# A graph network on one core: weighing and first residual on VectorE, mean and own part added up by TensorE in PSUM, rows of scale and shift read from PSUM

## The edit

In stage 0 `residual` moves from GpSimd to VectorE, the rows gamma and beta are copied once to PSUM and read there, one PSUM buffer of the transposes goes to hold them, and the engines' orders are rearranged. In the middle attention stages `weigh` moves from GpSimd to VectorE; the sums are divided into a tile `mean` and the own rows are multiplied by own weight over divisor into `z`; TensorE transposes both by products with the identity that add up in PSUM; the third layer's bias is put into PSUM by a product of a row of ones with the bias row. Other stages read their rows of gamma and beta from PSUM.

```diff
 # stage 0
-            psT = [pb(f"psT{i}", [P, TS * P], c) for i in range(2)]
+            psT = pb("psT", [P, TS * P], c)
+            psR = pb("psR0", [P, 2, D], c)
+            gammarow, betarow = psR[:, 0, :], psR[:, 1, :]
...
-                        nc.gpsimd.tensor_tensor(rest[s.par][:, :, :], own[s.par][:, :, :], spread(rows["L0_gnn_beta"], U), ALU.add).then_inc(s_rest, 1)
...
+                        v.tensor_tensor(rest[s.par][:, :, :], own[s.par][:, :, :], spread(betarow, U), ALU.add).then_inc(s_rest, 1)
...
-                        wait(pe, s_ev, s.n * 3 + q - 1)
+                        wait(pe, s_ev, s.n * 3 + q)
...
-                        v.tensor_tensor(zs, zs, spread(rows["L0_gnn_gamma"], U), ALU.mult).then_inc(s_scaled, 1)
+                        v.tensor_tensor(zs, zs, spread(gammarow, U), ALU.mult).then_inc(s_scaled, 1)
 # two stages of the second block, the last attention stages: likewise gammarow, betarow
...
 # middle attention stages
-                        unrolled(pool, [(weigh, 2), (lead_sums, 1), (add_bias, -1)] if k_ == 1 else [(weigh, 2), (lead_sums, 1)])
+                        unrolled(pool, [(lead_sums, 1)])
...
                         def product(s):
+                            wait(pe, s_ev, s.n)
                             pe.wait_ge(s_avg, s.n + 1)
-                            wait(pe, s_ev, s.n)
+                            pe.wait_ge(s_self, s.n + 1)
                             for j in range(TS):
-                                m = t.transpose(psT[:, j * P:(j + 1) * P], z[s.par][:, j, :], ident[:, :])
+                                t.matmul(psT[:, j * P:(j + 1) * P], mean[s.par][:, j, :], ident[:, :], start=True, stop=False)
+                                m = t.matmul(psT[:, j * P:(j + 1) * P], z[s.par][:, j, :], ident[:, :], start=False, stop=True)
...
-                                m = t.matmul(psG[s.par][:, j // 2, j % 2 * TW:(j % 2 + 1) * TW], xT[:, j * P:(j + 1) * P], wgat[:, k_ + 1, :], start=True, stop=True)
+                                ps = psG[s.par][:, j // 2, j % 2 * TW:(j % 2 + 1) * TW]
+                                if k_ == 1:
+                                    t.matmul(ps, ones[0:1, :], b2row[0:1, :], start=True, stop=False)
+                                m = t.matmul(ps, xT[:, j * P:(j + 1) * P], wgat[:, k_ + 1, :], start=k_ == 0, stop=True)
...
-                        turn = [(own_share, 0), (scan(0), 1), (divisor, 0), (add_sums, 0), (scan(1), 1), (inverse, 0), (scan(2), 1), (average, 0), (scan(3), 1)]
-                        pipelined(dve, [*turn, (own_scores, -1)])
+                        pipelined(dve, [(divisor, 0), (scan(0), 1), (inverse, 0), (scan(1), 1), (average, 0), (own_weight, 0), (scan(2), 1), (own_part, 0),
+                                        (scan(3), 1), (weigh, 2), (own_scores, -1)])
```

More of the change, by code:

```diff
@@ L927, in store @@
                         sp.dma_start(slot_rows(X1, s.n), res[s.par][:, 0:TS, :]).then_inc(stored[s.par], 16)
-                    pipelined(sp, [(load, 1), (keep, 1), (store, -3)], ends=3)
+                    pipelined(sp, [(load, 2), (store, -2), (keep, 2)], ends=3)
                     for i in range(2):
@@ L974, in lead_sums @@
                             gather(pool, cap[:, :], AS, leadslot[:, 0:1], s_lead, last_slot)
-                    unrolled(pool, [(residual, -1), (fetch_own, 1), (lead_sums, 1), (place_records, 2), (fetch, 3)], ends=3)
+                    unrolled(pool, [(place_records, -1), (fetch, 3), (fetch_own, 1), (lead_sums, 1)], ends=3)
                     for i in range(2):
@@ L1026, in transposes @@
                         for j in range(TS):
-                            m = t.transpose(psT[(s.par + q) % 2][:, j * P:(j + 1) * P], own[s.par][:, g * TS + j, :], ident[:, :])
+                            m = t.transpose(psT[:, j * P:(j + 1) * P], own[s.par][:, g * TS + j, :], ident[:, :])
                         m.then_inc(s_tr, 1)
@@ L1040, in turns @@
                         return lambda s: transposes(s, q)
-                    pipelined(pe, [(products(1), 0), (edges(0), 2), (messages(2), 1), (products(2), 0), (edges(1), 2), (turns(1), 1), (messages(3), 1),
-                                   (messages(0), 2), (edges(2), 2), (products(0), 1), (turns(2), 1), (messages(1), 2), (edges(3), 2), (turns(0), 2)], ends=3)
+                    pipelined(pe, [(messages(2), 1), (edges(0), 2), (turns(0), 1), (products(2), 0), (products(0), 1), (messages(3), 1), (turns(1), 1), (edges(1), 2),
+                                   (messages(0), 2), (edges(2), 2), (turns(2), 1), (messages(1), 2), (products(1), 1), (edges(3), 2)], ends=3)
                 @block.scalar
@@ L1063, in part @@
                             wait(act, s_out, u - 2)
-                            sc.copy(xT[:, q, :], psT[(s.par + q) % 2][:, :]).then_inc(s_ev, 1)
+                            sc.copy(xT[:, q, :], psT[:, :]).then_inc(s_ev, 1)
                         return part
@@ L1113, in _ @@
                     v.memset(acc[:, :, :], 0.0).then_inc(s_set, 1)
+                    v.tensor_copy(gammarow, rows["L0_gnn_gamma"][:, :]).then_inc(s_set, 1)
+                    v.tensor_copy(betarow, rows["L0_gnn_beta"][:, :]).then_inc(s_set, 1)
                     v.tensor_copy(rec[:, :, 4], gidx[:, 0:EPP]).then_inc(s_rows, 1)
-                    dve.wait_ge(s_set, 1)
+                    dve.wait_ge(s_set, 3)
                     dve.wait_ge(s_iota, 1)
@@ L1184, in first_stats, with residual @@
                         stats(ch1, 0, y[s.par], s_var1)
+                    def residual(s):
+                        for k in range(TS):
+                            slot_rows_moved(dve, s, k)
+                        nodes_loaded(dve, s)
+                        wait(dve, s_added, free(s, 1))
+                        v.tensor_tensor(rest[s.par][:, :, :], own[s.par][:, :, :], spread(betarow, U), ALU.add).then_inc(s_rest, 1)
                     def scale(s):
@@ L1200, in second_stats @@
                         stats(ch2, 1, z[s.par], s_var2)
-                    pipelined(dve, [(masks(2), 2), (scan(3), 1), (second_stats, -2), (masks(3), 2), (add_bias(0), 1), (scan(0), 2), (masks(0), 3),
-                                    (factors(ch2b, 1, s_std2, s_norm2, s_res), -2), (scale, -1), (scan(1), 2), (add_bias(1), 1), (add_rest, -1), (masks(1), 3),
-                                    (first_stats, 0), (add_bias(2), 1), (scan(2), 2), (factors(ch1b, 0, s_std1, s_norm1, s_app1), 0), (add_messages, 1)], ends=3)
+                    pipelined(dve, [(masks(2), 2), (second_stats, -2), (masks(3), 2), (scan(0), 2), (first_stats, 0), (masks(0), 3),
+                                    (factors(ch2b, 1, s_std2, s_norm2, s_res), -2), (add_bias(0), 1), (scan(1), 2), (factors(ch1b, 0, s_std1, s_norm1, s_app1), 0),
+                                    (add_bias(1), 1), (masks(1), 3), (scale, -1), (scan(2), 2), (add_bias(2), 1), (add_rest, -1), (add_messages, 1), (residual, 1),
+                                    (scan(3), 2)], ends=3)
             edges_gathered()
@@ L1326, in gnn_kernel @@
                 psO = [[pb(pre + f"psO{i}_{q}", [P, TS, D], c) for q in range(NQ)] for i in range(2)]
+                psR = pb(pre + "psR", [P, 2, D], c) if k_ else None
+                gammarow, betarow = (psR[:, 0, :], psR[:, 1, :]) if k_ else (rows["L1_gnn_gamma0"], rows["L1_gnn_beta0"])
                 loaded = names(pre, c, "own_loaded0", "own_loaded1")
@@ L1513, in _ @@
                         dve.wait_ge(s_set, 1)
+                        if k_:
+                            v.tensor_copy(gammarow, rows["L1_gnn_gamma1"][:, :]).then_inc(s_set, 1)
+                            v.tensor_copy(betarow, rows["L1_gnn_beta1"][:, :]).then_inc(s_set, 1)
+                            dve.wait_ge(s_set, 3)
                         ch1, ch1b, ch2, ch2b = Chain(dve, s_ch1, NT + 4 if k_ else 4), Chain(dve, s_ch1b, 1), Chain(dve, s_ch2, NT + 6), Chain(dve, s_ch2b, 1)
@@ L1577, in scale @@
                             dve.wait_ge(s_app1, s.n + 1)
-                            ch2.mark(v.tensor_tensor(z[s.par][:, :, :], z[s.par][:, :, :], spread(rows[f"L1_gnn_gamma{k_}"], NT), ALU.mult))
+                            ch2.mark(v.tensor_tensor(z[s.par][:, :, :], z[s.par][:, :, :], spread(gammarow, NT), ALU.mult))
                         def shift(s):
@@ L1582, in shift @@
                             dve.wait_ge(s_ch2, ch2.base + 1)
-                            ch2.link(v.tensor_tensor(zs, zs, spread(rows["L1_gnn_beta1"], NT), ALU.add))
+                            ch2.link(v.tensor_tensor(zs, zs, spread(betarow, NT), ALU.add))
                             dve.wait_ge(old_loaded[s.par], arrived(s))
@@ L1614, in gnn_kernel @@
                 sums = [sb(pre + f"sums{i}", [P, 2, TS, D], fp32, c) for i in range(2)] if LAST else None
-                psC = pb(pre + "psC", [P, D], c)
+                psCR = pb(pre + "psCR", [P, 3, D], c)
```

(34 more changed lines are left out.)

65 lines of the change are left out of this document (23 added, 42 removed).

## The computation

```python
def _L0_gnn_ref(h, edge_index, edge_type, W_self, b_self, W_rel, gamma, beta):
    out = h @ W_self.T + b_self
    for rid in range(8):
        w = (edge_type == rid)
        msgs = h[src] * w[:, None] @ W_rel[rid].T
        out = out + segment_sum(msgs, dst) / jnp.maximum(segment_sum(w, dst), 1.0)[:, None]
    x = relu(out)
    return layernorm(x) * gamma + beta
x = _layernorm(x + _L0_gnn_ref(x, ...))
...
def _gat_conv(x, src, dst, W, a_src, a_dst, b, concat):     # edges plus one self-loop for each node
    h = (x @ W).reshape(N, H, C)                            # H = 4, C = 32 (the third layer: 1, 128)
    e = leaky_relu((h * a_src).sum(-1)[src] + (h * a_dst).sum(-1)[dst], 0.2)
    p = exp(e - segment_max(e, dst)[dst])
    z = segment_sum(p, dst)
    alpha = p / (z[dst] + 1e-16)
    return segment_sum(h[src] * alpha[:, :, None], dst) + b
h = relu(_gat_conv(x, ..., W0, b0)); h = relu(_gat_conv(h, ..., W1, b1)); h = _gat_conv(h, ..., W2, b2)
x = _layernorm(x + layernorm(h) * gamma + beta)
```

## Baseline

| quantity | value |
|---|---|
| median of three runs | 6607.96 us (6604.67 to 6611.7) |
| the profiled execution's time, its span | 6597.53 us, 6595.6 us |
| mean granted TensorE clock | 0.741 |
| busy over the span: TensorE, VectorE, ScalarE, GpSimd | 60%, 73%, 52%, 60% |
| stage 0: first and last start of `residual` (50 turns) | 778.2 us, 1834.9 us |
| stage 0, 1300 to 1400 us: busy TensorE, VectorE, ScalarE, GpSimd | 85.8%, 94.2%, 75.8%, 81.1% |
| middle attention stage k_ = 0: sums cleared, tail of sums cleared | 5056.0 us, 5305.7 us |
| middle attention stage k_ = 1: the same | 5644.2 us, 5933.9 us |
| GpSimd's weighing there, 98 times: min, median, max | 1042, 1099, 1586 ns |
| GpSimd's bias there (k_ = 1), 50 times: min, median, max | 1262, 1265, 1372 ns |

### Its profile

The page is one execution under the profiler, slowest core; times in us unless marked ns, Lnnn a source line. Parts: engine busy times, 40 slices in busy tenths (PEclk is TensorE's granted clock), DMA queues, the critical chain, the costliest instruction groups (busy, mean ns, idle before and its releaser), DMA issues. The chain is left out here.

```text
span 6595.6 us, 91710 instructions
## 1 busy us (share of the span) xinstructions
PE 3932.2 (60%) x18682; PEld 2794.3 (42%) x18682; DVE 4832.1 (73%) x15281; ACT 3410.6 (52%) x8351; POOL 3986.8 (60%) x3584
## 2 busy tenths in 40 slices
PE   5877788888849976665443444266795610350076
PEld 2344566666636654443232222266794510340021
DVE  7788588999968766665756566488547777887797
ACT  0122377777768875554646344376542256126565
POOL 4774488888747767776777777300374057347556
PEclk9999999999969886665555555688897555555566
DMA  6100123232335554444566666699894555345453
GB/s 223 44 0 0 36 95 97 95 98 94 96 117 202 191 168 124 120 121 131 159 152 155 162 185 181 204 333 336 295 336 151 183 188 185 107 139 193 149 154 119
DMA packets 434809, 1008.72 MB, mean 153 GB/s; under 512 B 107516, under 2 KB 112639, under 8 KB 434620
## 3 DMA queue, kind: packets, MB, share of 16 engines
q1 hardware_dynamic: 322100, 853.19, 37.2%
q0 software_dynamic: 107712, 151.92, 10.4%
q10 hardware_dynamic: 4808, 1.72, 0.1%
HBM read 519.97 MB, written 493.43 MB: 154 GB/s over the span
## 5 line engine op out<-in xcount | busy, mean ns | idle before, releaser
L541 POOL DMA_INDIRECT xrow<-T,gidx x588 | 614.4, 1045 | 710.0 <-POOLq L564 508.8
L541 POOL DMA_INDIRECT r_X<-E,gidxb x392 | 427.9, 1092 | 151.0 <-issue 109.5
L1734 PE MATMUL r_psO<-bias_L_gnn_b_l,ones 1*128 1x512 f32 x200 | 203.4, 1117 | 434.6 <-ACT r_z L1772 434.6
L992 PE MATMUL psX<-mask,X 128*128 128x512 f32 x784 | 385.8, 615 | 96.3 <-DVE mask L1125 57.8
L1438 PE MATMUL r_psO<-bias_L_gnn_b_l,ones 1*128 1x512 f32 x400 | 275.4, 774 | 186.3 <-ACT r_xT L1467 186.3
L1005 PEld LDWEIGHTS psM<-wrel,eT 128*128 128x128 f32 x3136 | 366.4, 192 | 25.6 <-issue 25.6
L1005 PE MATMUL psM<-wrel,eT 128*128 128x128 f32 x3136 | 374.4, 275 | 0.0
L2251 PE MATMUL r_w_psX<-ownal,mside 128*128 128x4 f32 (+1 forms) x12 | 3.0, 352 | 580.0 <-PEq L564 580.0
L1056 ACT COPY eT<-psX 128x1024 f32<-128x1024 f32 x196 | 197.6, 1008 | 282.9 <-PE psM L1005 167.8
L1812 DVE SCALAR_TENSOR_TENSOR r_acc<-r_acc,sameb,r_X 128x128 f32<-128x128 f32 x588 | 207.3, 353 | 173.1 <-ACT r_X L1750 119.7
L1442 PE MATMUL r_psO<-wsage,r_xT 128*128 128x128 f32 x1600 | 331.1, 327 | 0.0
(11 more groups left out here) (441 smaller groups left out, 14406.3 us busy)
## 6 DMA issues: line engine op xcount, KB each, us to landing
T<-r_lin_out SPq DMA_DIRECT2D x100, 544.0 KB
AS<-r_acc SPq DMA_DIRECT2D x147, 256.0 KB, 2.9
T<-n_tout SPq DMA_DIRECT2D x50, 544.0 KB, 3.6
r_lin_nodes<-T SPq DMA_DIRECT2D x50, 544.0 KB
r_s_own<-T SPq DMA_DIRECT2D x100, 272.0 KB, 2.8
T<-r_s_tout SPq DMA_DIRECT2D x100, 272.0 KB, 2.1
r_fin_nodes<-T SPq DMA_DIRECT2D x50, 544.0 KB, 3.8
GS<-r_s_acc SPq DMA_DIRECT2D x98, 264.0 KB, 2.1
```

The source lines that it names most:

```text
L541: pool.indirect_dma_start(out=dst, out_offset=None, in_=table, in_offset=bass.IndirectOffsetOnAxis(ap=index, axis=0), bounds_check=last, o ...
L992: m = t.matmul(psX[:, half * 512:(half + 1) * 512], X[:, s.par * TS + k, :], mask[:, k % 2, half * 512:(half + 1) * 512], start=True, stop ...
L1734: t.matmul(psO[i % 2][q][:, :, :], ones[0:1, :], biases["L1_gnn_b_l1"][0:1, :, :], start=True, stop=False)
```

## A guess before measuring

The prediction took VectorE, busy about 94% of a turn, to bound stage 0, with TensorE second; stage 0, middle attention stages and rows in PSUM summed as 6608 - 85 - 20 - 25 = 6478 us, range 6385 to 6585.

## On the chip

Run time went up by 2.5%.

The changed kernel takes 6774.91 us (median of four runs, 6760.48 to 6795.93) against 6609.83 us before (four runs, 6604.67 to 6621.45). The ratio is 1.025, with a 95% interval from 1.0216 to 1.0284: slower by 165 us. The profiled execution has a span of 6758.8 us, 163.2 us more than the 6595.6 us of before.

The account below looks back on a forecast made before the run.

Parts of the forecast that it names:

- The clock decides ... I expect about 0.9.: Middle attention stages: TensorE's granted clock, 0.55 before, was expected near 0.9, giving turns of some 4.3 and 5.5 us.
- The strongest way to the other side: Middle attention stages: the clock stays at half, they take 870 us, and the kernel ends near 6780 us.
- Turns of 3.9 and 5.0 us at full clock, 9.4 us for the second stage at half.: Estimated TensorE turns in the first and second middle attention stages, including a 0.9 us ReLU hole; first at half, 7.2.
- 530 us: Forecast time of both middle attention stages, 40 us of starts and ends included, against 540 to 550: -20 us.
- GpSimd's weighing and bias stretch VectorE's steps, and that goes.: Middle attention stages: scan steps stretched from 0.35 to 1.13 us by GpSimd's work would no longer be stretched.
- Stage 0: the stall of 3.9 us goes, VectorE gets 1.75 us more, a turn falls by 1.7 us, 85 us in all.: Stage 0: moving the residual to VectorE takes a turn from 21.6 to 19.9 us; 50 turns give -85 us.
- the second bound: Stage 0: TensorE, busy 86% (18.6 us a turn) at full clock, limits the turn next after VectorE.
- Reading the rows of scale and shift from PSUM returns 25 us: Where gathers bound a stage: GpSimd's gathers, grown from 1.0 to 1.7 us beside VectorE's two-SBUF-operand products, partly shorten: -25 us.

## Afterwards

### Why the prediction was wrong

It forecast 6478 us, in a range from 6385 to 6585, and faster; the kernel takes 6774.91 us and is slower. The main cause of the outcome is the bias of the third attention layer, put into PSUM by products of a single row that alternate with 128-row products. With them the second middle attention stage ran at half of TensorE's clock and took 488.1 us against 289.7 before; with the same products spanning 128 rows, and nothing else changed, it took 246.2 us and the kernel 6532.04 us. With the bias products left out it took 234.9 us, and with the one-row products grouped ahead of the others 305.1 us. With one-row products added to the first such stage, that stage went from 232.1 to 492.6 us as well.

- *"The clock decides ... I expect about 0.9."* This is the step that failed: that with holes of under a microsecond in a turn the granted clock would be near full in both middle attention stages. It held in the first stage, which has no bias product: clock 0.95, 232.1 us, against an estimate of 4.3 us a turn and 20 us for the ends, 235 us. In the second the clock was 0.50 with TensorE 92% busy, and the stage took 488.1 us against an estimated 295 (5.5 us a turn and 20). The step looked only at how busy TensorE would be and how short its holes; it took all instructions as alike. The Trainium skill, page "TensorE: Matmul & The Clock Gate", section "What's actually happening", says that the gate is set by how busy TensorE has been. By that rule this stage should have run at full clock; here the measurement differs, and it decides: the stage with one-row products stays at 0.50 over 100 us of which TensorE is busy for 91.84, and with the same products spanning 128 rows it is at 1.00, busy for 81.39.
- *The strongest way to the other side: "the clock stays at half in the attention stages, ... near 6780 us".* The measured time is near this, but not by this sum. Its own terms, 6608 + 325 for stages of 870 instead of some 545 us, less 85 and 25, would have made 6823 us. The stages took 720.2 us, one of them at the upper level, while stage 0 gave 58 us less than forecast and the stretch behind the second stage grew by 21.5 us. That the time came near is luck.
- *Turns of 3.9 and 5.0 us at full clock, 9.4 us for the second stage at half.* The full-clock term of the second stage was good: 4.7 us a turn was seen with 128-row bias products (5627.70 to 5632.39 us, in the run padded with zeros). The half-clock term was too small: 10.3 us, because between one-row and 128-row products the weight load no longer overlaps, and 16 such instructions take 5.9 us where twice 2.18 us had been counted. The sum has a slip as well: the two stages had taken 249.7 + 289.7 = 539.4 us, so that 530 us would have been 9 us less and not 20.
- *GpSimd's weighing and bias stretch VectorE's steps, and that goes.* Right: the longest step of the sums along the tiles is 357 ns after, 1312 ns before.
- *Stage 0: the stall of 3.9 us goes, VectorE gets 1.75 us more, a turn falls by 1.7 us, 85 us in all.* The stall went, and the longest of the 12-element operations is 0.173 us (4.171 before). But a turn fell only from 21.6 to 21.2 us. The sum counted engines' work and not the order of GpSimd's gathers, which the change also rearranged: own rows came behind source rows, whose buffers TensorE frees late. From 800 to 1800 us GpSimd waited 198 us for these buffers, none before, and TensorE 116 us for the own rows, 55.6 before. With own rows gathered first a turn is 18.7 us, TensorE is 99% busy, and the kernel takes 140 us less than the changed one. That is the second bound that the prediction had named, TensorE's 18.6 us of work a turn. So the stall went as foretold, and the longer wait swallowed most of the gain. How much of the 2.9 us a turn (21.6 to 18.7) comes from the stall and how much from the other engines' new orders was not taken apart.
- *Reading the rows of scale and shift from PSUM returns 25 us, as GpSimd's gathers get shorter.* The direction held, at half the size: the second and third block together gained 13.4 us, 12.9 of them in the third. There the gathers got shorter in the mean, from 1146 to 1065 ns in its first stage and from 1092 to 1051 ns in the others. No run changed these rows alone. In stage 0 a gather beside a product that reads gamma from PSUM took 1.02 us, and one beside a sum of two SBUF tiles 2.52 us. The Trainium skill, page "GPSIMD Engine Reference", section "Specifications", says that GpSimd's SBUF interfaces are shared with VectorE and that VectorE's instructions with two SBUF inputs contend for them; the trace agrees. In the attention layers nothing came back: the mean of their 588 gathers is 1045 ns before and 1056 ns after, and the stretch between the two middle stages 338.5 and 339.8 us.

With the bias products spanning 128 rows and own rows gathered first, the kernel takes 6391.4 us, just inside the range and 87 us below the forecast. This form of the change is faster, as forecast, and by more, above all in stage 0.

### What to carry to other kernels

A product of a single row (ones times a bias) is cheap by its columns and dear by its company: between 128-row products it exposes each weight load (0.75 us a pair against 0.46 at half clock, 0.43 against 0.23 at full), and it can keep TensorE's clock at half through a whole stage that is over 90% busy. Where operands in 128 partitions are at hand, an identity or a zero-padded form costs about 11 us in 50 turns. Grouping the one-row products ahead of the others was worth 183 us of 242, but was only run into a PSUM tile that nothing reads; whether it does as well with the sums in place is not shown. And when work is moved off an engine whose order is rearranged at the same time, follow what its first instruction waits for and who waits for its last: GpSimd was busy for 66% of a stretch in the middle of stage 0 and its gathers were still what TensorE waited for.

### What the runs showed of the hardware

- The granted clock stood at 0.50 in a stage in which TensorE was 92% busy and never idle for over 0.9 us, and rose to 0.97 to 1.00 in the middle of that stage when the eight one-row instructions of a turn were left out or made to span 128 rows, even with 127 of these rows zero. Grouped, they let it swing within a turn, at 0.76 in the mean. What in the one-row form the clock answers to is only partly settled: without the alternation 183 of 242 us were gone, and the other 59 stayed. The grouped form still has two switches between one-row and 128-row products a turn, and its share wasn't taken apart.
- The clock is not simply stuck in such a stage: it rose now and then for a few microseconds (0.82 in the mean from 5670 to 5680 us, 0.77 from 5850 to 5860 us) and fell back while one-row products alternated with the others.
- A 12-element VectorE operation with two inputs in SBUF can be held up until GpSimd's neighbour has ended: it lasted 4.06 us beside a GpSimd sum of 3.45 us, and 0.17 us elsewhere.
